# Writing out the engines' programs call by call for the second half of a two-layer mixer, with longer runs in the loads of the score operands

### What is the reference?

```python
# layer 0: linear attention (elu + 1) gates with a network that mixes heads within a token
att = softmax(einsum('bthd,btgd->bthg', q, k) / sqrt(HD)); out = einsum('bthg,btgd->bthd', att, v)
x = x + (out @ Wo + bo); combined = einsum('btd,edf,bte->btf', h2, We, gate)   # 8 experts
# layer 1: causal attention, 16 heads of 8, ALiBi bias, q, k, v with low-rank additions
s = einsum('bhqd,bhkd->bhqk', q, k) / sqrt(dh) + slopes * (i - j)
s = where(j <= i, s, NEG_INF)
out = einsum('bhqk,bhkd->bhqd', softmax(s), v) @ Wp.T
# layer 1: ffn of 512 with ternary weights, gelu, and a second layer norm on the hidden values
x = x + s * g
```

### What does the change do?

From step 9 of layer 0 on, the loops of all four computing engines are replaced by lists of calls. The calls are nearly the same; their order is new, and other on each engine. Beside that:

- `qa` is laid out by query tile first, so one load of a query part writes runs of 2,048 elements a row, not of 128.
- A query part is stored as soon as it is split, with a semaphore of its own, not all three parts with the last.
- The keys are loaded in four transfers of four heads each, which write all 72 rows at once, not in three transfers of 24 rows with all heads; the scores of a head wait for the quarter with its head.
- A transfer of maxima rows is issued as soon as its part is ready, not after all three.
- The transpose and the product of the last projection are two calls; the division of the outputs is a call of its own.

```diff
-        qa = sb("qa", [ROWS, H, QT * P], BF16)
+        qa = sb("qa", [ROWS, QT, H, P], BF16)
...
-        rows_k = [sem(f"rows_k{i}") for i in range(PIECES)]
+        rows_k = [[sem(f"rows_k{i}_{g}") for g in range(NQ)] for i in range(PIECES)]
...
-        STEPS = NT + 6
+        STEADY = 9
...
-        AHEAD = {(11, 2): (0, 2), (12, 0): (2, 4), (12, 1): (4, 6), (12, 2): (6, 8), (13, 0): (8, 10), (13, 1): (10, 12), (13, 2): (12, 14)}
-        FIRST_U = 14
-        FFN = 2
...
-            def query_operands(qt):
-                sp.wait_ge(part3, 2 * qt + 1)
-                sp.dma_start(split_q[qt].rearrange("a p t -> p a t"), parts_q[:, :, rows_at(qt)]).then_inc(stored_q[qt], 16)
-                sp.wait_ge(stored_q[qt], 16)
+            def store_queries(qt):
+                for part, split in enumerate((part1, part2, part3)):
+                    sp.wait_ge(split, 2 * qt + 1)
+                    sp.dma_start(split_q[qt, part], parts_q[:, part, rows_at(qt)]).then_inc(stored_q[qt][part], 16)
+
+            def load_queries(qt):
                 for part in range(PARTS):
-                    src = split_q[qt, part].rearrange("(d h) t -> d h t", d=HD)
-                    sp.dma_start(qa[part * BLOCK:(part + 1) * BLOCK, :, rows_at(qt)],
-                                 src.unsqueeze(0).broadcast_to([PARTS, HD, H, P])).then_inc(rows_q[qt], 16)
+                    sp.wait_ge(stored_q[qt][part], 16)
+                    src = split_q[qt, part].rearrange("(d h) t -> d (h t)", d=HD)
+                    sp.dma_start(qa[part * BLOCK:(part + 1) * BLOCK, qt].rearrange("r h t -> r (h t)"),
+                                 src.unsqueeze(0).broadcast_to([PARTS, HD, H * P])).then_inc(rows_q[qt], 16)
...
+            def load_keys(piece):
                 for part in range(PARTS):
                     sp.wait_ge(stored_k[piece][part], 16)
-                for block in range(PARTS):
-                    sp.dma_start(ka[block * BLOCK:(block + 1) * BLOCK, piece].rearrange("r h t -> r (h t)"),
-                                 split_k[piece].rearrange("a (d h) t -> (a d) (h t)", d=HD)).then_inc(rows_k[piece], 16)
+                for g in range(NQ):
+                    heads = slice(g * QUAD, (g + 1) * QUAD)
+                    src = split_k[piece].rearrange("a (d h) t -> (a d) h t", d=HD)[:, heads]
+                    sp.dma_start(ka[0:ROW_ALIBI, piece, heads],
+                                 src.unsqueeze(0).broadcast_to([PARTS, BLOCK, QUAD, W])).then_inc(rows_k[piece][g], 16)
 
             def maxima_rows(oct_):
...
-                sp.wait_ge(mp_ok, 3 * (oct_ + 1))
                 for part in range(PARTS):
-                    sp.dma_start(qa[row + part:row + part + 1, lo:lo + OCT, rows_at(qt)],
+                    sp.wait_ge(mp_ok, 3 * oct_ + part + 1)
+                    sp.dma_start(qa[row + part:row + part + 1, qt, lo:lo + OCT],
                                  mpart[:, oct_ % 2, part, :]).then_inc(m_in[oct_], 16)
...
@@ vector: after the loop over steps 1 to 8, a list of calls; a part of it @@
+            shift1(6)
+            maximum(1)
+            maximum(2)
+            maximum(3)
+            maximum(4)
+            combine(7)
+            add_x2(7)
+            maximum(5)
+            silu(7)
+            gated(7)
+            new_x(7)
+            new_statistics(7)
+            maximum(6)
+            shift1(7)
+            maximum(7)
+            maximum(8)
+            maximum(9)
+            minus_maxima(0)
+            second_norm_factor()
+            split_rest(K1)
+            maximum(10)
+            split_last(K1)
+            maximum(11)
...
@@ tensor @@
-                pe.wait_ge(rows_k[piece], 16 * PARTS)
+                pe.wait_ge(rows_k[piece][head // QUAD], 16)
...
@@ tensor: the loops over steps from 9 on and over the units become a list; its first part @@
+            project_values(5)
+            logits(7)
+            back(7)
+            experts(7)
+            unit_scores(0)
+            unit_scores(1)
+            unit_scores(2)
+            unit_scores(3)
+            transpose1(6)
+            unit_scores(4)
+            project_values(6)
+            unit_scores(5)
+            unit_scores(6)
+            unit_scores(7)
+            unit_scores(8)
+            transpose_maxima(0)
+            transpose1(7)
+            unit_scores(9)
             project_keys(1)
-            for e in range(UNITS + 12):
-                if e < UNITS:
-                    unit_exponents(e)
-                if e >= 5 and (e - 5) % QUAD == 0 and (e - 5) // QUAD < UNITS // QUAD:
-                    values((e - 5) // QUAD)
-                if e >= 9 and (e - 9) % QUAD == 0 and (e - 9) // QUAD < UNITS // QUAD:
-                    pick_outputs((e - 9) // QUAD)
-                u = FIRST_U + e
-                if u < UNITS:
-                    scores(u, u + 1)
...
+            unit_scores(10)
+            project_values(7)
+            unit_scores(11)
+            unit_scores(12)
+            hidden(0)
+            unit_exponents(0)
+            unit_scores(13)
+            unit_exponents(1)
+            unit_scores(14)
...
```

More of the change, by code:

```diff
@@ L765, in last_x @@
                 nc.vector.tensor_tensor(sgy[:, qt, :], sgy[:, qt, :], x_sb[:, qt * TP, :], ALU.add).then_inc(y1_ok, 1)
[L767 to L775, removed]
             statistics(0)
@@ L783, in _ @@
             mean_weights()
-            for n in range(1, STEPS):
+            for n in range(1, STEADY):
                 if live(n - 3):
@@ new lines, in _ @@
+            scores_max(7)
+            weighted(6, 1)
+            scores_shift(7)
+            gate_factor(4)
+            mean_square(5)
+            combine(4)
+            gate_logits(5)
+            logits_max(5)
+            add_x2(4)
+            normalise_heads(6)
+            split_last(Q0)
+            sums(7)
+            silu(4)
+            gated(4)
+            new_x(4)
+            new_statistics(4)
+            weighted(7, 0)
+            shift1(4)
+            weighted(7, 1)
+            sums_inverse(7)
@@ new lines, in _ @@
+            normalise_heads(7)
+            split_rest(K0)
+            mean_square(6)
+            gate_factor(5)
+            combine(5)
+            gate_logits(6)
+            logits_max(6)
+            add_x2(5)
+            split_last(K0)
+            silu(5)
+            gated(5)
+            gate_factor(6)
+            new_x(5)
+            new_statistics(5)
+            shift1(5)
+            split_rest(Q1)
+            combine(6)
+            mean_square(7)
+            split_last(Q1)
@@ new lines, in _ @@
+            add_x2(6)
+            gate_logits(7)
+            logits_max(7)
+            silu(6)
+            gated(6)
+            new_x(6)
+            gate_factor(7)
+            new_statistics(6)
+            maximum(0)
+            shift1(6)
[10 more added lines that the diff above has]
+            new_statistics(7)
@@ new lines, in _ @@
+            maximum(19)
+            maximum(20)
+            maximum(21)
+            maximum(22)
+            maximum(23)
+            minus_maxima(2)
+            maximum(24)
+            maximum(25)
+            maximum(26)
+            maximum(27)
+            maximum(28)
+            hidden(1)
+            hidden_statistics(0)
+            maximum(29)
+            normalise_hidden(0)
+            maximum(30)
+            maximum(31)
+            maximum(32)
+            minus_maxima(3)
+            maximum(33)
@@ new lines, in _ @@
+            maximum(34)
+            divide(0)
+            maximum(35)
+            maximum(36)
+            maximum(37)
+            maximum(38)
+            maximum(39)
+            hidden_statistics(1)
+            minus_maxima(4)
+            maximum(40)
+            normalise_hidden(1)
+            maximum(41)
+            maximum(42)
+            maximum(43)
+            maximum(44)
+            maximum(45)
+            maximum(46)
+            maximum(47)
+            piece_factors()
+            minus_maxima(5)
@@ L887, in _ @@
+            keep_y()
+            outputs(1)
+            silu_y()
+            last_x(0)
             outputs(2)
+            divide(1)
             last_x(1)
@@ L1150, in pick_outputs, with last_transpose, last_projection @@
                                  start=True, stop=True).then_inc(out_ps, 1)
-            def last_projection(qt):
+            def last_transpose(qt):
                 pe.wait_ge(o_norm, qt + 1)
                 pe.wait_ge(part3, K1 + 1)
+                need(pe, of_ok, qt)
+                nc.tensor.transpose(p_B[:, P:2 * P], o_sb[:, qt, :], ident).then_inc(of_ps, 1)
+            def last_projection(qt):
+                pe.wait_ge(of_ok, qt + 1)
                 need(pe, sgy_ok, qt)
-                nc.tensor.transpose(p_B[:, P:2 * P], o_sb[:, qt, :], ident).then_inc(of_ps, 1)
-                pe.wait_ge(of_ok, qt + 1)
```

(259 more changed lines are left out.)

139 lines of the change are left out of this document (47 added, 92 removed).

### What does the profiler show before the change?

The page is one execution under the profiler, slowest core; times in us unless marked ns, Lnnn a source line. Parts: engine busy times, 40 slices in busy tenths (PEclk is TensorE's granted clock), DMA queues, the critical chain, the costliest instruction groups (busy, mean ns, idle before and its releaser), DMA issues.

```text
span 215.8 us, 3597 instructions; the slowest of 8 cores (209.7 to 215.8 us)
## 1 busy us (share of the span) xinstructions
PE 160.4 (74%) x1101; PEld 107.5 (50%) x1101; DVE 138.6 (64%) x392; ACT 92.6 (43%) x275; POOL 86.4 (40%) x63
## 2 busy tenths in 40 slices
PE   0468995999798888964973717769088979898772
PEld 0225873797674657742540211335066766556661
DVE  3363989696989888887963858573175566654102
ACT  2125514205463647646775013243632554443450
POOL 8269257599999999949120020000020000000000
PEclk9999998899999999999688555696676988757995
DMA  4499000000000000001356100016300000000000
GB/s 109 111 251 186 6 0 3 0 0 2 0 0 3 0 3 0 0 15 25 107 119 122 37 20 1 28 49 137 83 3 1 3 1 6 1 3 0 16 3 12
DMA packets 7846, 7.90 MB, mean 37 GB/s; under 512 B 4527, under 2 KB 7280, under 8 KB 7672
## 3 DMA queue, kind: packets, MB, share of 16 engines
q1 hardware_dynamic: 7252, 7.11, 14.4%
q10 hardware_dynamic: 576, 0.56, 1.1%
HBM read 6.51 MB, written 1.11 MB: 35 GB/s over the span
## 4 chain that ended last, share of the span: by engine, by line
PE 26%; POOL 25%; DVE 17%; DMA 13%; issue 12%; SPq 2%; ACT 2%; ACTq 0%; DVEq 0%; POOLq 0%
POOL prod L1544 13%; POOL prod L1535 9%; PE p_F L1139 5%; PE p_S L1091 5%; DMA qa<-mpart 4%; DMA ka<-split_k 4%; DMA b_qkv<-in_b_qkv 3%; DVE prod L707 2%; PE p_M L1120 2%; PE p_C L1149 2%; PE p_C L1014 2%; DMA split_k<-parts_k 2%; POOL rstd L1554 1%; PE p_S L912 1%; PE p_M L1117 1%
## 5 line engine op out<-in xcount | busy, mean ns | idle before, releaser
L1544 POOL TENSOR_TENSOR prod<-att,qkv 128x1024 f32<-128x1024 f32 x16 | 37.8, 2386 | 8.6 <-ACT att L1311 8.6
L1412 ACT ACTIVATE prod<-p_M 128x386 f32<-128x386 f32 (+1 forms) x42 | 22.1, 536 | 34.5 <-PE p_M L1120 34.1
L707 DVE CUSTOM_DVE_ANT_0 prod<-p_S,masks 128x512 f32<-128x512 f32 x32 | 21.3, 687 | 17.9 <-PE p_S L1091 17.6
L1014 PE MATMUL p_C<-prod,w_a 128*128 128x256 f32 x128 | 31.7, 392 | 0.3 <-DVE att L525 0.3
L1535 POOL TENSOR_TENSOR prod<-qkv 128x1024 f32<-128x1024 f32 x16 | 30.6, 1935 | 1.3 <-DVE qkv L513 1.3
L1091 PE MATMUL p_S<-ka,qa 75*128 75x512 bf16 x48 | 23.1, 490 | 6.1 <-DVE m L707 2.2
L1014 PEld LDWEIGHTS p_C<-prod,w_a 128*128 128x128 f32 x128 | 24.0, 197 | 4.1 <-issue 1.0
L541 DVE TENSOR_REDUCE p_B<-prod 128x64 f32<-128x1024 f32 x16 | 19.5, 1216 | 1.1 <-POOL prod L1544 1.1
L710 DVE TENSOR_REDUCE m<-p_S 128x1 f32<-128x512 f32 x16 | 10.8, 684 | 14.6 <-PE p_S L1091 14.6
L1120 PEld LDWEIGHTS p_M<-qa,ka 78*128 78x128 bf16 (+1 forms) x168 | 15.1, 112 | 8.5 <-issue 5.7
L1369 ACT ACTIVATE em<-p_M,ge 128x128 f32<-128x128 f32 x64 | 18.5, 504 | 1.4 <-issue 1.4
(11 more groups left out here) (213 smaller groups left out, 306.7 us busy)
## 6 DMA issues: line engine op xcount, KB each, us to landing
ka<-split_k SPq DMA_DIRECT2D x6, 384.0 KB
w_c<-in_w_c SPq DMA_DIRECT2D x1, 768.0 KB
split_k<-parts_k SPq DMA_DIRECT2D x6, 128.0 KB, 1.7
w_b<-in_w_b SPq DMA_DIRECT2D x1, 644.0 KB
qa<-split_q SPq DMA_DIRECT2D x6, 96.0 KB
x_sb<-in_x SPq DMA_DIRECT2D x1, 384.0 KB, 7.8
b_ffn<-in_b_ffn SPq DMA_DIRECT2D x1, 320.0 KB
ka<-in_k_rows SPq DMA_DIRECT2D x1, 288.0 KB
```

The lines of the kernel that those rows point to most:

```text
L707: nc.vector.tensor_tensor_reduce(masked[:, u % 2, :], unit_bank(u), mask_qk, 1.0, LOWEST, ALU.add, ALU.max, dst).then_inc(s_max, 1)
L1014: last = nc.tensor.matmul(c_sc.rearrange("p (h g) -> p h g", g=H), ident, products[:, d], start=(d == 0), stop=(d == HD - 1))
L1412: nc.scalar.activation(pr[:, u % (2 * QUAD), 0:wide], e_bank(u)[:, 0:wide], ACT.Exp).then_inc(e_ok, 1)
L1544: nc.gpsimd.tensor_tensor(prod[:, t % 2, 1, part * HALF:(part + 1) * HALF].rearrange("p (h d g) -> p h d g", g=H, d=HD), w.unsqueeze(2).br ...
```

### What were the times without the change?

| | before |
|---|---|
| time, median of 3 runs | 221.51 us (217.56 to 224.69) |
| the profiled execution | 217.56 us |
| its span on the slowest core | 215.8 us (209.7 to 215.8 over the cores) |
| TensorE busy | 160.4 us, 74% of the span |
| VectorE busy | 138.6 us, 64% |
| ScalarE busy | 92.6 us, 43% |
| GpSimd busy | 86.4 us, 40% |
| chain that ended last | PE 26%, POOL 25%, DVE 17%, DMA 13%, issue 12% |

### What did the forecast say?

From about 93 us on, hand-overs were taken to set the stretch, with no engine full. Savings of 5 + 2 + 3 = 10 us off 221.5 gave a forecast of 211 us, range 203 to 219.

### Faster or slower?

New time over old: 0.9376, so faster.

The changed kernel takes 205.25 us (median of 4 runs, 205.04 to 205.69) where the kernel before takes 220.95 us beside it (217.56 to 224.69): 15.7 us less between the medians, with a ratio of 0.9376 (95% interval 0.9269 to 0.9483), so 6.2% less, which would be some 14 us. Run again later it took 205.09 us, a ratio of 0.9393 (0.9169 to 0.9618). Times are medians over all executions, while the ratios leave out those slowed by a lower clock on one half of the chip, and as that leaves a single execution of the kernel before in the comparison of 224.1 us, the times from it have no ratio.

The account below looks back on a forecast made before the run.

Parts of the forecast that it names:

- Step 1: Start of layer 1's scores: they wait 9.39 us for the first piece's whole key load; quarters save about 5 us.
- Step 2: Hand-over from layer 0: ready scores partly fill TensorE's 11.9 us of waits for normalised tiles, about 2 us.
- Step 3: Second group of maxima, queued behind the second piece's keys: those keys load earlier, since projected after ten scores, 3 us.
- The query rows: Loads of query rows: longer runs shorten loads that end before they are needed, 0 us.
- Step 4: The dense end, from 170 us on: it keeps its work, 0 us, perhaps a microsecond either way.
- The way to the other side: In-order engine lists: two or three late calls ahead of ready ones leave 220 us; within 2% 0.17, slower 0.08.

### Why the prediction came out in its range, though three of its four steps missed

I had predicted 211 us, 10 below the kernel before; it is 205.25, 15.7 below, inside the range of 203 to 219. The sign and the range were right; the reasons were mostly not, and that the sum came out near was luck.

**The main cause.** The gain comes of the written-out order of the calls. With the new order alone and every transfer as before, the kernel took 202.2 us against 224.1. What is left of it in the changed kernel lies mostly behind the ninth exponential, the first that needs the second group of maxima: it starts at 156.2 us, 156.7 before. With the new order cut off at the eighth exponential and the old loop behind it, the gain fell from 15.7 us to 5 (219.3 against 224.1, and 214.7 against 219.9 in a repeat). Ahead of the ninth exponential the order wins as well, but the new transfers take that back: with all transfers as before it started at 149.0 us. Behind it the old loop made ScalarE wait 22.4 us for TensorE's exponents, the new lists 5.8, on two cores at nearly the same granted clock (0.90 and 0.92 from 155 us on); TensorE's own idle time fell from 12.4 to 6.5 us there.

**Step 1: quarters of the key load start the scores 5 us earlier. Wrong in size, and the price was left out.** I took a quarter of the bytes for a quarter of the time. The first score came 2.3 us earlier, not 5 (2.2 against the changed kernel with its key loads put back), and the new loads run at 79 GB/s with 0.19 of the 16 transfer engines busy, as much as three of them, where the old ones had 156 GB/s and 0.73. The transfer was cut by heads, but its source now leads with a dimension of 3 (the three copies of the rows), where that of the old one led with 24. That dimension is my explanation by the shapes; the runs show the change of rate with the shape, not the rule behind it, and no kernel changed the dimension alone. The shorter rows are not the reason: per busy engine the new loads move 26 GB/s, the old ones 13. The Trainium skill, "DMA: Bandwidth & Descriptors", section "Why a DMA increments its semaphore by 16 and not by 1", has such a rule: a transfer runs on the largest number of engines, up to 16, that divides the slowest dimension on both sides. It gives 3 for the new shape and 12 for the old one, and the trace agrees (3.0 of 16, and 11.7).

**Step 2: TensorE's waits for layer 0's last tiles shrink, worth 2 us. Right in kind, too small.** They fell from 11.9 to 3.3 us, and the projection of the second piece's keys came 6.9 us earlier. With the old loop behind the eighth exponential and the slow key loads, the kernel is still about 5 us faster than before (219.3 against 224.1, 214.7 against 219.9), though its ninth exponential starts only 0.4 and 1.2 us earlier. The rest is shorter behind it, 54.3 and 52.4 us against 55.4, with 25 of the 48 score units begun at that point and not 23; that this head start makes the difference isn't shown.

**Step 3: the second group of maxima arrives earlier, because the keys of the second piece are sent earlier, worth 3 us. Wrong in sign.** Those keys were sent earlier, as I had said, but their load at 79 GB/s held the queue long enough to eat that: TensorE's longest wait for those maxima rose from 5.4 to 8.9 us. With the old key loads put back in the changed kernel it was 2.1 and 3.9 us on two cores, so the step holds where the load isn't slowed; the ninth exponential came 8.4 us earlier, and the time was 200.0 us against 224.1 for the kernel before, some 5 below the changed kernel's. With the new transfers on the old order the wait was 14.8 us and the time 230.6 against 224.1.

**The query rows, put at 0.** Between all transfers old (202.2 us) and only the key loads old (200.0) lie 2.2 us, so the new transfers of queries and maxima together are worth about that, 1.1% of the time; which of them gives it isn't shown.

**Step 4: the dense end keeps its work, 0 us. This is the step that failed to see the gain.** I had noted that TensorE stands at 13.1 and 13.4 us of 15 between 170 and 200 us, not full, and still put the stretch at 0 because its work stays the same. Two things were hidden in it. The clock stood at 0.89 and 0.66 in those two stretches, so part of "busy" was slowness: the matmuls behind 155 us took 47.9 us on the slowest core before and 40.0 after. And VectorE and ScalarE were at 9.76 and 7.50 of 15 us, which meant that TensorE's order decided when they had work. It takes both parts of the new order to use that: how scores, exponents and products alternate on TensorE, and where the calls of the hidden layer (the 512 hidden values of layer 1's network) stand. With the hidden layer alone back at its old places the kernel took 211.8 us (0.967), its second product standing in front of scores for which VectorE waited 6.67 us. With only the alternation of scores, exponents and products put back it took 218.8 us (0.999), its TensorE busy for 50.0 us behind the ninth exponential where the changed kernel takes 39.1. With both put back it took 214.7 us (0.972).

**The way to the other side,** late calls that stand ahead of ready ones, up to 5.1 us each, did not turn this kernel slower, but it exists: the order that had the hidden layer early and let one gelu wait behind a stalled maximum started the ninth exponential 6 us later and took 219.2 us (0.986), the one with the hidden layer early but without that wait 211.8 (0.967).

So the errors cancelled: 5 and 3 us were counted for a load in quarters and its consequences, where the new transfers in truth lose 3 us together (205.25 against 202.2), or 6 if each is read beside its own kernel before, and nothing was counted for a stretch that is 10 us shorter (45.4 against 55.4).

**What stays open.** Why the granted clock is low with the old alternation and the new place of the hidden layer is shown in part. On four of its eight cores the clock was up, and fell from 1.00 to 0.50 behind the second gelu: ScalarE's table loads kept TensorE idle for 2.4 to 2.5 us there, where the changed kernel has other matmuls in its list, idles 0.6 us or less and keeps 1.00 on all eight (on seven in its repeat). On the other four the clock was at 0.50 already, and what holds it there is not isolated. Nor do the runs divide the gain of that stretch cleanly between shorter waits and the higher clock; on two cores with a clock of 0.92 behind their ninth exponential it was 5.9 of 7.5 us in idle time.

### What carries over to other kernels?

A stretch in which one engine looks nearly full is still open to reordering when its clock is below 1.00 or the engines that it feeds are half idle: look at these two columns before you put it down at 0. When a transfer is cut up, work out its time from the rate of the new shape, not from its bytes; here the load cut into quarters ran at half the rate, and all that queued behind it paid. And two parts of an order can be worth 7 us together and nothing apart, so undo them one by one and both, before either is called the cause. Before a long block on one engine, such as a gelu with its table loads, see that the engine that feeds it has calls in its list that don't wait for it.

### What did the runs show of the hardware that I had not expected?

TensorE's granted clock can stay at 0.50, the 1.2 GHz level, over 35 us in which the engine is busy for 32.76 us (core 3 of the kernel with the scores, exponents and products in their old alternation and the hidden layer late). On core 0 of the changed kernel it went to 1.00 within 10 us of the same stall, for the second maxima, with 32.85 us busy in the same 35. The Trainium skill, "TensorE: Matmul & The Clock Gate", section "What's actually happening", says that activity releases the throttle; by the profile's busy time, whose ends are modelled, this core doesn't bear that out, and the measurement decides.

The second gelu costs two table switches amid the exponentials. On core 0 of the changed kernel (timeline):

```profile
167.94 1.28 ACT L1597 ACT_TABLE_LOAD   x1
...
169.24 0.63 ACT L1597 ACTIVATE mn<-mn 128x512 f32<-128x512 f32 x1
...
169.89 1.28 ACT L1612 ACT_TABLE_LOAD   x1
```

Each takes 1.28 us and the next activation follows at once: 3.2 us in all with the gelu. The kernel before did both gelus together and spared one pair of loads; the changed one spends it, and is faster. What such a block costs depends on what TensorE has to do meanwhile: it idled 0.3 us at a time here, and 2.5 us, with the clock falling to 0.50 behind it, where the old alternation left it nothing ready.
